# A decoder layer on one core: head-group turns in pairs on two row tiles, and the background work placed by a table

**Trace summary.** How to read it: one execution, slowest core, us unless ns; L and a number is a source line. 1 busy time by engine, 2 the same in 40 slices (tenths; PEclk the granted TensorE clock), 3 DMA queues, 4 the chain that set the end, 5 groups by cost and what they waited for, 6 DMA issues and landing times.

```text
span 817.4 us, 22328 instructions
## 1 busy us (share of the span) xinstructions
PE 696.7 (85%) x7677; PEld 487.9 (60%) x7759; DVE 406.5 (50%) x1292; ACT 347.2 (42%) x867; POOL 374.8 (46%) x554
## 2 busy tenths in 40 slices
PE   2486969899999999999999999899925999999972
PEld 1244545556566666666666666566514999999820
DVE  5443435443455665655556545322143555555445
ACT  1113334433365455554555555322212555555423
POOL 4512242421153384474663655353647444444545
PEclk9756677955799999999999999655556999999996
DMA  4452022320032041041140031200012222212182
GB/s 119 135 186 79 1 91 71 92 70 2 1 109 67 15 139 52 17 131 45 53 121 18 28 85 36 68 14 28 14 52 61 66 64 62 60 55 64 43 231 77
DMA packets 74423, 55.61 MB, mean 68 GB/s; under 512 B 9024, under 2 KB 70981, under 8 KB 74338
## 3 DMA queue, kind: packets, MB, share of 16 engines
q1 hardware_dynamic: 69954, 45.92, 19.5%
q0 software_dynamic: 4384, 8.53, 3.0%
HBM read 33.62 MB, written 19.23 MB: 65 GB/s over the span
## 4 chain that ended last, share of the span: by engine, by line
PE 73%; DVE 8%; issue 6%; POOL 5%; DMA 3%; DVEq 2%; ACT 2%; SPq 1%; POOLq 0%; ACTq 0%
PE ST L633 11%; PE AV L652 9%; PE S L825 7%; PE ST L636 7%; PE AV L744 7%; PE W L697 4%; PE SM L679 4%; PE SM L837 3%; PE AV L837 3%; PE SM L669 3%; PE SM L674 2%; PE ST L744 2%; DVE xn L1027 2%; DVEq L1256 2%; PE S L608 2%
## 5 line engine op out<-in xcount | busy, mean ns | idle before, releaser
L1035 DVE TENSOR_REDUCE nmp<-S 128x4 bf16<-128x512 f32 (+1 forms) x256 | 148.1, 581 | 191.1 <-PE S L608 189.5
L873 ACT ACTIVATE prob<-ST 128x512 f32<-128x512 f32 (+1 forms) x256 | 152.0, 594 | 164.7 <-PE ST L636 164.0
L633 PE MATMUL ST<-nmt,onesr 32*77 32x128 bf16 (+1 forms) x1024 | 167.3, 239 | 26.3 <-DMA ks<-k_parts 10.5
L633 PEld LDWEIGHTS ST<-nmt,onesr 32*77 32x77 bf16 (+1 forms) x1024 | 111.9, 114 | 90.3 <-issue 67.6
L986 ACT ACTIVATE va<-S,b1s 128x128 f32<-128x128 f32 x288 | 82.1, 368 | 83.4 <-PE S L825 83.4
L1491 POOL DMA_INDIRECT expert_out<-va,prob x72 | 70.2, 974 | 78.0 <-DVE va L1283 71.6
L652 PE MATMUL AV<-prob,va 77*32 77x128 f32 (+1 forms) x2048 | 95.2, 311 | 0.0
L1372 POOL TENSOR_SCALAR ve<-mv 128x1 f32<-128x1 f32 x64 | 15.1, 237 | 157.8 <-DVE mv L1072 157.2
L636 PE MATMUL ST<-q2s,k2s 32*77 32x128 f16 x512 | 83.1, 238 | 0.0
L825 PE MATMUL S<-va 128*128 128x128 f32 x576 | 80.5, 284 | 1.7 <-DVE va L1271 1.3
L636 PE MATMUL ST<-qs,ks 32*128 32x128 f16 x512 | 80.3, 233 | 0.0
(11 more groups left out here) (192 smaller groups left out, 1250.2 us busy)
## 6 DMA issues: line engine op xcount, KB each, us to landing
prob<-routed SPq DMA_DIRECT2D x72, 65.0 KB, 1.8
qs<-q_parts SPq DMA_DIRECT2D x32, 128.0 KB, 2.6
ks<-k_parts SPq DMA_DIRECT2D x32, 128.0 KB, 2.5
q2s<-q_parts SPq DMA_DIRECT2D x32, 128.0 KB, 2.7
va<-expert_out SPq DMA_DIRECT2D x16, 256.0 KB, 4.6
k2s<-k_parts SPq DMA_DIRECT2D x32, 77.0 KB
xin<-x SPq DMA_DIRECT2D x8, 256.0 KB, 3.0
q_parts<-rpart SPq DMA_DIRECT2D x8, 256.0 KB, 2.1
```

Of the source, the lines that this page charges most:

```text
L633: mm(o, onesr[rows, b, 0:st.keys], nmt[rows, st.at % 2, :], start=True, stop=False)
L873: act.activation(prob[0:st.keys, j, :], ST[j % 2][0:st.keys, :], ACT.Exp, scale=SCALE).then_inc(s_exp, 1)
L1035: V.tensor_reduce(nmp[:, st.at % 2, row_tile(p), 0:NB], S[p % 2][:, 0:NB * st.keys].rearrange("p (b k) -> p b k", b=NB), AX.X, ALU.max, ne ...
```

**Old kernel.**

- median of 3 runs: 821.37 us (819.34 to 832.12)
- the profiled execution: 819.34 us, span 817.4 us
- mean granted TensorE clock: 0.844
- busy: PE, PEld, DVE, ACT, POOL: 696.7, 487.9, 406.5, 347.2, 374.8 us
- first and last matmul L660, one in each of 64 steps: 42.4 and 572.4 us
- chain that ended last, by engine: PE 73%, DVE 8%, issue 6%, POOL 5%, DMA 3%

**Task.**

```python
x = x + attn(layernorm(x))                       # 16 heads, rope on q and k
    # scores = q k^T / sqrt(8);  softmax;  scores @ v;  @ Wp + bp
x = x + xattn(layernorm(x), ctx, ctx)            # the same without rope, 77 keys
xn = layernorm(x)
logits = xn @ Wg + bg                            # top 2 of 8, softmax over the two
out = sum over the two chosen experts e of  score_e * (gelu(xn @ W1[e] + b1[e]) @ W2[e] + b2[e])
x = layernorm(xn + out) * gamma + beta           # as the reference composes it: x + ffn(layernorm(x))
```

**Patch.**

- `shifted` takes two turns `j` = 2m, 2m+1 at once. For each head their maximum products and key products alternate on two row tiles; the scores of the step two ahead run on the other two (`row_tile` is now `p + 2`). One wait for both exponentials and one for both maxima stands ahead of each pair. `S` and `ST` have a semaphore for each buffer.
- The idle product ahead of every second turn goes; those ahead of the values (three each) stay.
- `plan()` makes a table of which background item stands at which step and place. Groups 0 and 1 are both prepared ahead of the first step, later ones four self steps ahead.
- Constants that only the routing and the experts read (`LATER`), and the clearing of `va2`, move behind the first loads; the experts' weights are loaded from step 20 on, one expert a step. From step 55 on GpSimd norms a step's result one step earlier.

```diff
-PERIOD = {
-    (0, 0): [(0, "q", 1), (1, "rq", 1), (2, "k", 1), (3, "rk", 1)],
...
-FIRST_ITEMS = [(name, 0) for name in ("xnt", "q", "rq", "k", "rk", "v")] + [("xnt", 1)]
+NORM = 3
+LATE = 55
...
+def plan():
+    items, jobs = {}, {}
...
+    for g in range(NG):
+        own = SELF_STEP[g * GS + GS - 1]
+        if g >= 2:
+            free = SELF_STEP[(g - 2) * GS + GS - 1]
+            job(free - 3, "statistics", g)
+            job(free - 2, "normed", g)
+            put(free - 1, 2, "xnt", g)
+            for j, name in enumerate(("q", "rq", "k", "rk")):
+                put(free, j, name, g)
+            job(free, "turned", g)
+            job(free + 1, "halved", g)
+            put(free + 1, 3, "v", g)
+            job(free + 3, "add_bias", g)
+        turned = own + NORM
+        free = CROSS_STEP[(g - 2) * GS + GS - 1] + 1 if g >= 2 else 0
+        asked = max(turned + 1, free)
+        keys = asked if g >= 2 else turned - 2
+        put(turned, 2, "x2t", g)
+        put(asked, 0, "q2", g)
+        put(keys, 2, "k2", g)
+        put(keys + 1, 2, "v2", g)
...
+        last = CROSS_STEP[g * GS + GS - 1]
+        chosen = last + NORM
+        if last >= LATE:
+            put(chosen, 0, "x3t", g)
+            put(chosen, 2, "log", g)
+            chosen += 1
+        else:
+            put(chosen, 3, "x3t", g)
+            put(chosen + 1, 1, "log", g)
+            chosen += 2
+        job(last + NORM, "keep", g)
+        if chosen < NS:
+            job(chosen, "mark", g)
+            put(chosen, 1, "pos", g)
+            job(chosen, "place", g)
+            job(chosen + 1, "scatter", g)
+            job(chosen + 2, "scatter", g)
...
+FIRST_ITEMS = [(name, g) for g in range(2) for name in ("xnt", "q", "rq", "k", "rk", "v")]
...
         def row_tile(p):
-            return (p + 1) % NJ
+            return (p + 2) % NJ
...
-            def shifted(st, j, beside=None):
-                if j == 0:
+            def shifted(st, m, beside):
+                if m == 0:
                     pe.wait_ge(s_nmt, st.at + 1)
-                c = NJ * st.at + j + 1
-                if c > 2:
-                    pe.wait_ge(s_exp, c - 2)
+                pe.wait_ge(s_exp, NJ * st.at + 2 * m)
                 if beside:
-                    scores_ready(beside, j)
-                if j % 2 == 0:
-                    dense(1, ST[0][:, :])
-                rows = slice(32 * j, 32 * j + 32)
+                    if m == 0:
+                        rows_there(beside)
+                    pe.wait_ge(s_max, NJ * beside.at + 2 * m)
+                def part(j, b):
+                    rows = slice(32 * j, 32 * j + 32)
+                    return rows, ST[j % 2][0:st.keys, b * L:(b + 1) * L]
+                pair = (2 * m, 2 * m + 1)
                 for b in range(NB):
-                    o = ST[j % 2][0:st.keys, b * L:(b + 1) * L]
-                    q, k = heads_of(st, j, b)
-                    mm(o, onesr[rows, b, 0:st.keys], nmt[rows, st.at % 2, :], start=True, stop=False)
+                    for j in pair:
+                        rows, o = part(j, b)
+                        mm(o, onesr[rows, b, 0:st.keys], nmt[rows, st.at % 2, :], start=True, stop=False)
                     if beside:
-                        score(beside, j, b)
-                    last = mm(o, k, q, start=False, stop=True)
-                last.then_inc(s_st, 1)
+                        score(beside, 2 * m, b)
+                    for j in pair:
+                        rows, o = part(j, b)
+                        q, k = heads_of(st, j, b)
+                        ins = mm(o, k, q, start=False, stop=True)
+                        if b == NB - 1:
+                            ins.then_inc(s_st[j % 2], 1)
+                    if beside:
+                        score(beside, 2 * m + 1, b)
...
             def step(st):
                 after, before, last = near(st, AHEAD), near(st, -1), near(st, -2)
-                for j in range(NJ):
-                    shifted(st, j, beside=after if j < NJ - 1 else None)
...
+                shifted(st, 0, after)
+                if last:
+                    projected(last)
+                background(st, 0)
+                if before:
+                    dense(3, AV[:, 2 * L:4 * L])
+                    values(before, 1)
+                if near(st, 1):
+                    maxima_turned(near(st, 1))
+                background(st, 1)
+                shifted(st, 1, after)
+                if before:
+                    sums_turned(before)
+                background(st, 2)
+                values(st, 0)
+                if before:
+                    rows_turned(before)
+                background(st, 3)
```

More of the change, by code:

```diff
@@ L100 @@
 CROSS_STEP = {st.seq: st.at for st in STEPS if st.cross}
[L103 to L109, removed]
-def items_at(st, j):
[L114 to L126, removed]
@@ L129, in places, with put, job @@
[L129 to L136, removed]
+def plan():
+    items, jobs = {}, {}
+    def put(step, turn, name, g):
+        items.setdefault((step, turn), []).append((name, g))
+    def job(step, what, g):
+        jobs.setdefault((step, what), []).append(g)
+    for g in range(NG):
[19 more added lines that the diff above has]
+        put(keys + 1, 2, "v2", g)
+        job(asked, "rows_q2", g)
+        job(keys, "rows_k2", g)
+        job(keys + 1, "load_ctx", g + 1)
+        last = CROSS_STEP[g * GS + GS - 1]
[15 more added lines that the diff above has]
+            job(chosen + 2, "scatter", g)
+    return items, jobs
@@ L139, in item, with jobs_at @@
+ITEMS, JOBS = plan()
+def items_at(st, j):
+    return ITEMS.get((st.at, j), [])
+def jobs_at(step, what):
+    return JOBS.get((step, what), [])
+FIRST_ITEMS = [(name, g) for g in range(2) for name in ("xnt", "q", "rq", "k", "rk", "v")]
+STEP_ITEMS = [it for st in STEPS for j in range(NJ) for it in items_at(st, j)]
+TAIL_ITEMS = [(name, NG - 1) for name in ("x3t", "log", "pos")]
+ITEM_NO = {it: n for n, it in enumerate(FIRST_ITEMS + STEP_ITEMS + TAIL_ITEMS)}
 def item(name, g):
@@ L315, in decoder_layer @@
         s_const = sem("s_const")
+        s_later = sem("s_later")
+        s_set2 = sem("s_set2")
         s_x = [sem(f"s_xin{i}") for i in range(2)]
@@ L321, in decoder_layer @@
         s_xfree = sem("s_xfree")
-        s_S = sem("s_S")
+        s_S = [sem(f"s_S{i}") for i in range(2)]
         s_max = sem("s_max")
@@ L331, in decoder_layer @@
         s_res = sem("s_res")
-        s_st = sem("s_st")
+        s_st = [sem(f"s_shift{i}") for i in range(2)]
         s_exp = sem("s_exp")
@@ L448, in decoder_layer @@
             (idb[:, :], ident_bf), (wraw2, w_cross[:, 0:2, :]), (wcross[:, :, :], w_cross[:, 2:4, :]),
[L449 to L452, removed]
+            (bcross[:, :], b_cross), (bprow, bp.partition_broadcast(P)), (borow, bo.partition_broadcast(P)),
+        ) + tuple((bqk2[32 * b:32 * b + 32, :], by_row(b_cross, 3, b)) for b in range(NB)) + tuple(
+            (onesr[32 * j:32 * j + 32, :, :], ones_rows[32 * j:32 * j + 32, j, :, :]) for j in range(NJ))
+        LATER = (
+            (upperb[:, :], upper), (etab[:, :, :], ebase), (wgs[:, :], wg), (rowid[:, :, :], row_id),
+            (bgrow[:, :], bg.partition_broadcast(P)), (b1s[:, :], b1),
             (b2row[:, :], b2.rearrange("e d -> (e d)").partition_broadcast(P)),
             (gammar[:, :], gamma.partition_broadcast(P)), (betar[:, :], beta.partition_broadcast(P)),
-        ) + tuple((bqk2[32 * b:32 * b + 32, :], by_row(b_cross, 3, b)) for b in range(NB)) + tuple(
-            (onesr[32 * j:32 * j + 32, :, :], ones_rows[32 * j:32 * j + 32, j, :, :]) for j in range(NJ))
-        SET_STEPS = 7
+        )
+        SET_STEPS = 5
         block = stack.enter_context(nc.Block())
@@ L491, in park, with spread @@
                 sp.dma_start(dram.rearrange("h p n -> p h n"), parts).then_inc(s_park[name], 16)
-            def spread(name, dram, rows, g, first):
+            def spread(name, dram, rows, g, first, last):
                 sp.wait_ge(s_park[name], 16 * (g + 1))
+                if g >= 2:
+                    for k in range(2):
+                        sp.wait_ge(s_st[k], NJ // 2 * (last[(g - 2) * GS + GS - 1] + 1))
                 for c in range(4):
@@ L498, in spread, with park_q, park_k, spread_q @@
                     sp.dma_start(rows[c::4, :, :], dram[h].rearrange("(b i) n -> i b n", b=NB)).then_inc(s_rep[name], 16)
-            def rows_q(g):
+            def park_q(g):
                 sp.wait_ge(s_parts, 2 * g + 1)
                 park("q", q_parts, rpart[:, 0, :, :], g)
-                spread("q", q_parts, qs[:, g % 2, :, :], g, True)
-            def rows_k(g):
+            def park_k(g):
                 sp.wait_ge(s_parts, 2 * g + 2)
                 park("k", k_parts, rpart[:, 1, :, :], g)
-                spread("k", k_parts, ks[:, g % 2, :, :], g, False)
+            def spread_q(g):
+                spread("q", q_parts, qs[:, g % 2, :, :], g, True, SELF_STEP)
```

(218 more changed lines are left out.)

10 lines of the change are left out of this document (1 added, 9 removed).

**Estimate beforehand.** TensorE was taken to set the pace of the attention stage. Savings of 52 us on full-clock and 38 us on slow steps gave 821 - 90 = 731, said as 740 us for some clock loss, range 692 to 808.

**Outcome.** New time over old: 0.879, so faster.

The changed kernel takes 722.21 us (median of 12 runs, 714.23 to 728.03) against 821.09 us of the kernel before beside it: a ratio of 0.879, 95% interval 0.876 to 0.882. The forecast was 740 us, in a range of 692 to 808. Executions of one kernel differ by up to some per cent, the longer ones mostly at a lower granted clock, so the quickest executions of a run are given too where a comparison hangs on it.

What follows compares the result with a forecast made beforehand.

Steps and rivals of the forecast that it cites:

- TensorE set the pace: Attention stage: TensorE busy 93.97 of 100 us at clock 1.00, ScalarE and VectorE only 53 and 61.
- The cost of a pair: Two turns with two score groups on four row tiles: 0.7 to 0.8 us, against about 0.57 with perfect overlap.
- The saving of a step at full clock: Attention steps at full clock: net 1.3 us each, on about 40 steps 52 us.
- new waits: Ahead of each pair, for both score and both shifted buffers to be free: 0.3 us a step charged.
- The idle products of a step: Two idle products ahead of the turns in each attention step: removing them saves another 0.6 us.
- The saving at half clock: Slow attention steps: TensorE's terms nearly double, the other engines' do not, so 1.6 us each, 38 us in all.
- 24 slow steps: Number of attention steps taken to run at the slow clock: about 24, beside about 40 at full clock.
- the preparation of two groups: Start of the kernel: the early second group costs about 10 us and saves about as much in later waits.
- clock loss: Allowance on the whole kernel for some loss of granted clock: 740 us said instead of 731.
- The way to the other side: Clock stays 0.50 in the full-clock stage, about 90 us added to 40 fast steps, ending near 865 us; slower 0.09.

**Why the prediction was right in its outcome, and where its terms were off.**

**Main cause.** TensorE set the pace of the attention steps, and the change lets two turns of head groups go through it in the time of one. A pair of turns with two groups of scores takes 0.55 us at full clock, as long as a single turn with one group took. The pairs, with the order of work that goes with them and without the idle products ahead of the turns, but without the new table, took 734.6 us where the kernel before takes 821: 86 of the 99 us are theirs. With the turns of each pair in series that kernel took 774.5, so about 40 us go with interleaving the two turns. They are not all overlap at a given clock: over eight steps at nearly full clock interleaving is worth 0.27 us a step, over 44 steps some 12 us by estimate, at half clock it is 0.89 us a step, and the kernel in series was granted less clock too (0.91 in steps 10 to 53 against 0.96). The other part, about 47 us, comes with the new order and the idle products left out, which brought nothing when they were left out alone. In the trace of the kernel in series the second turn already begins on its own row tile 0.24 us after the first (300.27 and 300.03 us), while the first still runs, and the pair takes 0.79 us. How much of the 47 us is this overlap and how much the fewer waits and the scores of the fourth turn, which now run beside it, was not separated.

**The cost of a pair.** The prediction took 0.7 to 0.8 us, because twice the instructions might need more time. They do not: 0.55 us. The Trainium skill, "TensorE: Matmul & The Clock Gate", section "Why this matters for your kernels", says that matmuls of few rows, each in a row group of its own, run at the same time and start at most 4 ns apart; the trace agrees to its resolution, with scores at 130.09 us beside maximum products at 130.08.

**The saving of a step at full clock.** Forecast 1.3 us net (1.6 less 0.3 of new waits); measured 7.23 to 6.10, or 1.13, the latter at a mean clock of 0.97. The mis-sized terms are two. The idle products of a step were put at 0.6 us, and taking them out alone gave 0.38, putting them back 0.42; and the two pairs were put at 0.15 to 0.25 us too much each. The new waits were sized right: TensorE waited 1.6 us in eight steps before and 4.1 with the pairs alone, 0.3 us more a step. So the net came near in part because one saving was put too large and the other too small.

**The saving at half clock.** Forecast 1.6 us, measured 10.36 to 7.28, or 3.1: at half clock TensorE was busy almost without a gap (30.7 of 31.8 us in the kernel before), so every part of the saving counted more than double (0.86, 1.33 and 0.89 for the idle products, the order and the interleaving, against 0.38, 0.48 and 0.27). The step that failed was to take half of the doubled saving because the other engines do not slow down: the busiest of them, GpSimd, worked 16 of those 31.8 us, and in two such steps with the pairs alone (464.08 to 478.64 us) TensorE waits for nothing. The prediction also counted some 24 slow steps; the clocks of the three stretches before (0.71, 0.92 and 0.68) come to about 170 us at half clock, some 17 steps of 10.4 us by estimate.

**The start and the early steps.** The prediction let the preparation of two groups cost 10 us and give as much back. It cost 1 us (the first step's maxima are turned at 43.3 us instead of 42.4), and steps 0 to 9 fell from 110.4 to 68.4 us. The pairs alone brought them only to 99.8, with 16.3 us of waits for the next group's keys left; so some 31 us there belong to the table, the earlier preparation and the moved loads, which of them was not tried apart. The granted clock of these steps rose with it, from 0.71 before to 0.81 with the pairs alone and 0.90 in the changed kernel, so fewer waits and a faster TensorE are both in the 42 us.

**What was given back.** The prediction allowed 9 us for clock loss and nothing for waits that the table brings. The table does not gain everywhere: in one execution each, the pairs alone took 266.6 us from step 10 to 53, and the changed kernel 280.6, at a mean clock of 0.91 instead of 0.96; TensorE waits there 9.4 us in four places for GpSimd's normalised rows. Whether these waits let the clock fall was not tested. In the last ten steps the turns save 3 us in each step without background, yet the stretch fell only from 86.1 to 83.6 us: the last group's queries and keys go out to memory and back (a chain from 423 to 437 us), and TensorE waits 6.0 us for the keys and 5.4 for GpSimd. Its clock there is lower as well, 0.58 against 0.68 before; with one idle product put back ahead of each pair it was 0.81 and the stretch took 80.3 us.

**The way to the other side.** The prediction's rival was that the clock stays at half without the idle products. With those products taken out alone it is what happens in part: the clock of steps 10 to 53 fell from 0.92 to 0.84, and the kernel did not get faster (ratio 0.996, interval 0.988 to 1.005). Together with the pairs it did not decide: the mean clock is 0.849 against 0.844, and putting the products back raised it (0.868 to 0.904) but cost time, 16 us by the medians (737.9) and 5 and 10 us by the two quickest executions.

**How near the sum was.** The forecast's 90 us of savings (81 with its allowance for the clock) stand against 99, in part by luck: too small at half clock and in the early steps, with too many slow steps, and with 9 us for losses where the table alone lost 14 in steps 10 to 53.

**What to carry to other kernels.**

Where matmuls use a quarter of the array's rows and follow each other on one row tile, look for a second independent chain and issue the two alternately, into different accumulators; free buffers for both with one wait, and give the waiting time to other matmuls. Price idle products with both their time and the clock they hold: here nothing was gained by removing them alone, and putting them back into the kernel with the pairs cost 5 to 16 us. A saving on TensorE was worth more than twice as much where the granted clock was at half (3.1 us a step against 1.1), so look at the clock of each stretch before multiplying by the number of steps.

**What was not expected of the hardware.**

Four row tiles at once did not slow one another: 16 products of turns and 8 of scores, each with its own weight load, went in 0.55 us, with the next pair of maximum products on the same two row tiles 0.11 to 0.12 us after the last, as within one turn before. The Trainium skill, "TensorEngine Tiling (Array Packing)", section "Gotcha 1: PSUM Pressure", says that different row tiles can't use the same PSUM bank at the same time. The four streams here write four tiles of a bank each (two of scores, two of turns); no run here put two into one.
